# Two histograms of node numbers, split at 64 instead of 128

**Trace summary.** The page is one execution under the profiler, slowest core; times in us unless marked ns, Lnnn a source line. Parts: engine busy times, 40 slices in busy tenths (PEclk is TensorE's granted clock), DMA queues, the critical chain, the costliest instruction groups (busy, mean ns, idle before and its releaser), DMA issues.

```text
span 2872.5 us, 50209 instructions
## 1 busy us (share of the span) xinstructions
PE 2348.0 (82%) x18212; PEld 1875.4 (65%) x18212; DVE 1984.7 (69%) x3882; ACT 1022.2 (36%) x1659; POOL 1506.5 (52%) x1546
## 2 busy tenths in 40 slices
PE   7786777777778999999999945778778777787887
PEld 6685666666667888888777735555555555555554
DVE  8897999999993443444555556777777777777775
ACT  0004666666661000000111134444444444444434
POOL 1282000000005774774777557777777777777740
PEclk9999999999999999999999967999999999999998
DMA  3015565565558998998777734666666666666663
GB/s 86 7 23 147 213 237 219 219 234 214 227 221 308 341 339 319 328 346 317 273 255 265 248 103 130 207 202 204 198 204 196 198 203 203 207 197 205 197 188 114
DMA packets 248463, 613.41 MB, mean 214 GB/s; under 512 B 66956, under 2 KB 176614, under 8 KB 220784
## 3 DMA queue, kind: packets, MB, share of 16 engines
q1 hardware_dynamic: 164160, 391.07, 39.5%
q0 software_dynamic: 62976, 155.91, 17.7%
q10 hardware_dynamic: 21168, 64.23, 6.3%
HBM read 512.91 MB, written 99.02 MB: 213 GB/s over the span
## 4 chain that ended last, share of the span: by engine, by line
PE 46%; ACT 20%; DVE 12%; issue 9%; POOL 6%; DMA 4%; ACTq 3%; DVEq 0%; SPq 0%; POOLq 0%
PE acc L1758 18%; PE pair L1812 7%; ACT r_l L845 6%; DVE sc L1308 4%; PE acc L1698 4%; ACT r_zq L789 4%; PE pair L1829 4%; POOL r_oh L702 4%; PE psA L1636 3%; ACT r_l L847 3%; POOL r_rows L713 3%; DVE r_rows L1306 2%; ACTq L772 2%; PE pair L1718 2%; PE pair L1848 1%
## 5 line engine op out<-in xcount | busy, mean ns | idle before, releaser
L713 POOL DMA_INDIRECT r_rows<-kv_tab,idx_cur x882 | 837.2, 949 | 302.0 <-issue 300.5
L1758 PE MATMUL acc<-r_zq,r_rows 128*128 128x256 f16 x5733 | 656.8, 273 | 8.2 <-DMA r_rows<-adj 4.4
L702 POOL DMA_INDIRECT r_oh<-z_tab,src_all x540 | 528.6, 979 | 226.0 <-issue 165.9
L1758 PEld LDWEIGHTS acc<-r_zq,r_rows 128*128 128x128 bf16 x5733 | 563.1, 98 | 88.8 <-issue 15.2
L1812 PE MATMUL pair<-r_zq,r_l 128*128 128x128 f32 x1764 | 237.5, 289 | 161.2 <-DVE r_rows L1306 90.9
L1829 PE MATMUL pair<-r_oh,r_w 128*128 128x512 bf16 (+1 forms) x1716 | 365.3, 368 | 0.0
L789 ACT CAST r_zq<-pair 128x784 bf16<-128x784 f32 x392 | 306.1, 837 | 163.5 <-PE pair L1718 162.9
L694 POOL DMA_DIRECT2D z_tab<-r_zq x49 | 26.5, 542 | 614.3 <-DVE r_zq L1087 614.3
L1812 PEld LDWEIGHTS pair<-r_zq,r_l 128*128 128x128 f32 x1764 | 214.8, 197 | 194.6 <-DVE r_rows L1306 111.1
L1886 PE MATMUL acc<-r_rows,r_oh 128*128 128x136 f32 x1764 | 226.4, 289 | 85.7 <-DVE r_rows L1320 85.7
L1886 PEld LDWEIGHTS acc<-r_rows,r_oh 128*128 128x128 f32 x1764 | 218.1, 198 | 106.8 <-issue 106.6
(11 more groups left out here) (229 smaller groups left out, 3480.1 us busy)
## 6 DMA issues: line engine op xcount, KB each, us to landing
r_rows<-adj SPq DMA_DIRECT2D x117, 1568.0 KB
adj<-r_zq SPq DMA_DIRECT2D x49, 1568.0 KB, 5.4
r_oh<-adj SPq DMA_DIRECT2D x132, 512.0 KB, 4.3
r_rows<-in_edge_attr ACTq DMA_DIRECT2D x49, 1152.0 KB, 5.6
r_tab<-drow_tab SPq DMA_DIRECT2D x49, 576.0 KB, 4.3
r_rows<-kv_tab,idx_cur POOLq DMA_INDIRECT x882, 2.8
r_oh<-z_tab,src_all POOLq DMA_INDIRECT x540
r_rows<-adj SPq DMA_DIRECT2D x12, 640.0 KB, 4.5
```

Source lines behind the costliest of these rows:

```text
L702: pool.indirect_dma_start(zrows[:, n % 2, k, :], None, z_tab[t], bass.IndirectOffsetOnAxis(ap=src_all[:, w, k:k + 1], axis=0)).then_inc(s_ ...
L713: pool.indirect_dma_start(rows[:, w.mod(2), k * D2:(k + 1) * D2], None, kv_tab, bass.IndirectOffsetOnAxis(ap=idx_cur[:, w.mod(2), k:k + 1] ...
L1758: m = mm(acc[:, G % 2, 0:D2], lhs, rhs, start=(s == 0), stop=(s == steps - 1))
```

**Timings so far.**

| what | value |
|---|---|
| median of 3 runs | 2880.45 us (2879.47 to 2881.59) |
| profiled execution, its own time | 2874.24 us |
| span of the profiled execution | 2872.5 us |
| TensorE, busy share of the span | 82% |
| VectorE, busy share of the span | 69% |
| ScalarE, busy share of the span | 36% |
| GpSimd, busy share of the span | 52% |
| TensorE line 1636 (the products), share of the chain that ended last | 3% |

**Computes.**

```
src, dst: int32, 106250 node numbers each, 0 to 6249
def _segment_sum(src, seg, n):
    return jax.ops.segment_sum(src, seg, n)
def _scatter_add(tgt, idx, src, axis=0):
    return tgt.at[idx].add(src)
```

**Modification.** Both histograms split a node number at 64: the low part has 64 values and the high part 98. The weights have 64 columns, the streamed side has 98, and the PSUM result is 64x98. After each histogram VectorE copies this result to SBUF, and two f32 products join its even and odd columns into 128 rows and 49 columns: one with the first 64 rows of the identity, one with the identity shifted by 64 columns (upper_half), a new constant of GpSimd. The iota has 98x34 values a partition instead of 128x34.

```diff
@@ -43,6 +43,8 @@
 TILES8 = [(a, min(a + 8, K)) for a in range(0, K, 8)]
 NT = len(TILES8)
 CREDIT = 2
+HL = P // 2
+HH = 2 * NW
 L1_STEPS = 3
 
 
@@ -247,15 +249,15 @@
...
-        rep, at = carve(r_st, 0, (P, HJ), BF16)
+        rep, at = carve(r_st, 0, (HH, HJ), BF16)
         pack, at = carve(r_st, at, (NCH, BR, 2 * ROW), I32, CB)
-        packf, _ = carve(r_st, P * HJ // 2, (NCH, BR, 2 * ROW), F32, CB)
+        packf, _ = carve(r_st, HH * HJ // 2, (NCH, BR, 2 * ROW), F32, CB)
...
-        hlo, at = carve(r_rows, 0, (2, P, HJ), BF16)
-        hhi, at = carve(r_rows, at, (2, NW, HJ), BF16)
+        hlo, at = carve(r_rows, 0, (2, HL, HJ), BF16)
+        hhi, at = carve(r_rows, at, (2, HH, HJ), BF16)
...
@@ -360,6 +362,8 @@
         std_h = sb("std_h", [P, 1])
         rstd_h = sb("rstd_h", [P, 1])
         ident = sb("ident", [P, P])
+        upper_half = sb("upper_half", [HL, P])
+        halves = sb("halves", [HL, 2, HH])
         ident16 = sb("ident16", [P, P], BF16)
         wbase = sb("wbase", [P, NW])
         minus_p = sb("minus_p", [P, 1])
...
@@ -645,16 +649,18 @@
         def _(pool):
             pool.sem_inc(s_free, CREDIT)
             small = dict(channel_multiplier=0, allow_small_or_imprecise_dtypes=True)
-            nc.gpsimd.iota(rep[:, :, :], pattern=[[1, P], [0, HJ]], base=0, **small).then_inc(s_const, 1)
+            nc.gpsimd.iota(rep[:, :, :], pattern=[[1, HH], [0, HJ]], base=0, **small).then_inc(s_const, 1)
             nc.gpsimd.memset(X[:, NW - 1, :], 0.0).then_inc(s_const, 1)
             nc.gpsimd.memset(ident[:, :], 0.0).then_inc(s_const, 1)
+            nc.gpsimd.memset(upper_half[:, :], 0.0).then_inc(s_const, 1)
             nc.gpsimd.memset(tri[:, :], 1.0).then_inc(s_const, 1)
             nc.gpsimd.memset(upper[:, :], 1.0).then_inc(s_const, 1)
             nc.gpsimd.memset(empty[:, :], -1).then_inc(s_const, 1)
-            pool.wait_ge(s_const, 6)
+            pool.wait_ge(s_const, 7)
             nc.gpsimd.affine_select(out=ident[:, :], in_=ident[:, :], compare_op=ALU.not_equal, fill=1.0,
                                     base=0, pattern=[[-1, P]], channel_multiplier=1).then_inc(s_const, 1)
-
+            nc.gpsimd.affine_select(out=upper_half[:, :], in_=upper_half[:, :], compare_op=ALU.not_equal, fill=1.0,
+                                    base=HL, pattern=[[-1, P]], channel_multiplier=1).then_inc(s_const, 1)
             nc.gpsimd.affine_select(out=tri[:, :], in_=tri[:, :], compare_op=ALU.is_gt, fill=0.0,
                                     base=0, pattern=[[BN, WB]], channel_multiplier=-1).then_inc(s_const, 1)
             nc.gpsimd.affine_select(out=upper[:, :], in_=upper[:, :], compare_op=ALU.is_gt, fill=0.0,
@@ -955,17 +961,17 @@
             def split_nodes(i, flat):
                 dve.wait_ge(s_edges, 16 * (i + 1))
                 f = flat[0:EP, :]
-                setup(V.tensor_scalar(flat_i[0:EP, :], f, 7, None, ALU.arith_shift_right))
+                setup(V.tensor_scalar(flat_i[0:EP, :], f, 6, None, ALU.arith_shift_right))
                 setup(V.tensor_copy(hi16[0:EP, i, :], flat_i[0:EP, :]))
-                setup(V.tensor_scalar(flat_i[0:EP, :], f, P - 1, None, ALU.bitwise_and))
+                setup(V.tensor_scalar(flat_i[0:EP, :], f, HL - 1, None, ALU.bitwise_and))
                 setup(V.tensor_copy(lo16[0:EP, i, :], flat_i[0:EP, :]))
 
             def histogram(i):
                 def onehots(col, par):
-                    V.tensor_tensor(hlo[0:EP, par, :, :], lo16[0:EP, i, col].unsqueeze(1).to_broadcast([EP, P, HJ]),
+                    V.tensor_tensor(hlo[0:EP, par, :, :], lo16[0:EP, i, col].unsqueeze(1).to_broadcast([EP, HL, HJ]),
+                                    rep[0:EP, 0:HL, :], ALU.is_equal).then_inc(s_hoh, 1)
+                    V.tensor_tensor(hhi[0:EP, par, :, :], hi16[0:EP, i, col].unsqueeze(1).to_broadcast([EP, HH, HJ]),
                                     rep[0:EP, :, :], ALU.is_equal).then_inc(s_hoh, 1)
-                    V.tensor_tensor(hhi[0:EP, par, :, :], hi16[0:EP, i, col].unsqueeze(1).to_broadcast([EP, NW, HJ]),
-                                    rep[0:EP, 0:NW, :], ALU.is_equal).then_inc(s_hoh, 1)
                 h0 = i * HSTEPS
                 if i == 0:
                     onehots(slice(0, HJ), 0)
@@ -984,7 +990,9 @@
             split_nodes(0, flat_d)
             histogram(0)
             dve.wait_ge(s_hmm, HSTEPS)
-            V.tensor_copy(indeg[:, :], psA[:, 0:NW]).then_inc(s_ind, 1)
+            V.tensor_copy(halves[:, 0, :], psA[0:HL, 0:HH]).then_inc(s_hcp, 1)
+            dve.wait_ge(s_hjn, 1)
+            V.tensor_copy(indeg[:, :], psA[:, 2 * P:2 * P + NW]).then_inc(s_ind, 1)
             dve.wait_ge(s_off, 1)
             V.tensor_scalar(first_i[:, :], psB[0:1, 64:64 + NW], float(E - CHUNK), None, ALU.min).then_inc(s_first, 1)
             V.tensor_copy(off_i[:, 0:NW], psB[0:WB, 64:64 + NW]).then_inc(s_first, 1)
@@ -1019,9 +1027,11 @@
             dve.wait_ge(s_nover, 1)
             V.tensor_copy(n_over[:, :], psB[0:1, 160:161]).then_inc(s_case, 1)
             dve.wait_ge(s_hmm, 2 * HSTEPS)
+            V.tensor_copy(halves[:, 1, :], psA[0:HL, P:P + HH]).then_inc(s_hcp, 1)
+            dve.wait_ge(s_hjn, 2)
 
             V.tensor_scalar(clip[:, 0, :], indeg[:, :], 1.0, None, ALU.max).then_inc(s_histd, 1)
-            V.tensor_scalar(clip[:, 1, :], psA[:, 64:64 + NW], 1.0, None, ALU.max).then_inc(s_histd, 1)
+            V.tensor_scalar(clip[:, 1, :], psA[:, 3 * P:3 * P + NW], 1.0, None, ALU.max).then_inc(s_histd, 1)
             dve.wait_ge(s_histd, 2)
             setup(V.reciprocal(inv_cnt[:, :], clip[:, 0, :]))
             V.tensor_copy(clip[:, 0, 0:1], clip[:, 0, 0:1]).then_inc(s_clip, 1)
@@ -1626,14 +1636,14 @@
 
 
             def histogram(i):
-                at = i * 64
+                at = i * P
                 h0 = i * HSTEPS
 
                 def step(t, n, first=False, last=False):
                     par = t % 2
                     pe.wait_ge(s_hoh, n)
                     for j in range(HJ):
-                        m = mm(psA[:, at:at + NW], hlo[0:EP, par, :, j], hhi[0:EP, par, :, j],
+                        m = mm(psA[0:HL, at:at + HH], hlo[0:EP, par, :, j], hhi[0:EP, par, :, j],
                                start=(first and j == 0), stop=(last and j == HJ - 1), skip_group_check=True)
                     m.then_inc(s_hmm, 1)
                 step(h0, 2 * h0 + 2, first=True)
@@ -1642,6 +1652,10 @@
                         step(h0 + t, j * 4 + 2 * (h0 + t) + 2)
                 for t in (HSTEPS - 2, HSTEPS - 1):
                     step(h0 + t, 2 * (h0 + t) + 2, last=(t == HSTEPS - 1))
+                pe.wait_ge(s_hcp, i + 1)
+                joined = psA[:, (2 + i) * P:(2 + i) * P + NW]
+                mm(joined, ident[0:HL, :], halves[:, i, 0::2], start=True, stop=False)
+                mm(joined, upper_half[:, :], halves[:, i, 1::2], start=False, stop=True).then_inc(s_hjn, 1)
             pe.wait_ge(s_const, N_CONST)
             histogram(0)
             pe.wait_ge(s_ind, 1)
```

More of the change, by code:

```diff
@@ L428, in build @@
         s_be = sem("be_spread"); s_fold = sem("l3_folded"); s_foldc = sem("l3_fold_copied")
-        s_hoh = sem("hist_onehots"); s_hmm = sem("hist_products"); s_ind = sem("indegree_copied")
+        s_hoh = sem("hist_onehots"); s_hmm = sem("hist_products"); s_hcp = sem("hist_half_rows_copied"); s_hjn = sem("hist_halves_joined"); s_ind = sem("indegree_copied")
         s_tot = sem("window_totals"); s_totc = sem("window_totals_copied"); s_off = sem("offsets_summed")
@@ L490, in build @@
                  (X[0:LAST, NW - 1, :], A["x"][(NW - 1) * P:N, :])]
-        N_CONST = 12
+        N_CONST = 14
         TP1, TC1, MM1, VAR1, H1 = 3 * NW, 3 * NW, NW, 2 * NW, NW
```

**Forecast.** VectorE was taken to set the pace, TensorE close behind: 13.3 us saved over 50 steps, up to 18 us with less idling, joins costing about 0.75 us twice, start returning about 1 us; likeliest 15 us less, 2865.5 us, range 2860 to 2873.

**After the run.** Slower: a run takes 4.3% more time than it did.

| | before | changed |
|---|---|---|
| median | 2880.84 us (2879.47 to 2881.59, 4 runs) | 3005.33 us (3002.52 to 3008.34, 4 runs) |
| profiled execution, its own time | 2874.24 us | 3003.86 us |
| span of the profiled execution | 2872.5 us | 3002.1 us |

The changed kernel is slower: the ratio is 1.0433, with a 95% interval of 1.0415 to 1.0451, or 124.5 us between the medians.

A forecast was written before the change was run, and what follows sets the result against it.

The forecast's parts named there:

- The pace of a product: Histogram products on TensorE: 90 ns read as the weight load's pace, so 64 weight columns should make a product shorter.
- Its fallback: Histogram products on TensorE: at worst a product keeps about the same total of columns, 162 against 177.
- The load of fewer columns: Weight loads of the histogram products: 64 columns instead of 128 should shorten a product; the slower case had equal load cost.
- The worst case it named: Histogram products: 64-column load costs as much as 128, stream not overlapped; 120 ns a product, some 2915 us; slower 0.07.
- The forecast of 1.29 + 1.89 us a step: VectorE's two one-hot tiles per histogram step: about 3.18 us, 0.27 us less per step, 13.3 us over 50 steps.
- The joins: End of each histogram: a PSUM copy and a pair of small f32 products, with hand-overs about 0.75 us, twice.
- The start: Before the first histogram: the first iota of 6.1 us shrinks by a quarter; less new constants, about 1 us back.
- The way to the end: From both histograms, on the chain, to the kernel's end: nearly all of the gain was expected to reach the end.

**Why the prediction was wrong.**

The main cause of the 124.5 us: a product takes 173.8 ns instead of some 90 ns, since it streams 98 columns instead of 49, and these lie 68 bytes apart in memory, at about 1.77 ns a column (173.8 / 98). TensorE ran at its lower clock level, 1.2 GHz, in the histograms of both kernels, as far as the traces show. Two stretches of 850 products grew from 85.4 and 85.5 us to 147.7 us each, together by 124.6 us. With the weights back at 128 columns and the stream left at 98, a product took 176.4 ns and the kernel 3012.09 us. With the weights left at 64 columns and the 98 streamed columns laid next to each other, a product took 113.8 ns.

- **The pace of a product (the step that failed).** The prediction held that 90 ns is too long for a stream of 49 columns and read it as the pace of the weight load, so that half the weight columns would make a product shorter. The runs turn this round. With the stream doubled from 49 to 98 columns and the 128 weight columns kept, a product went from 90 to 176.4 ns; the stream of such spread columns is the slow part. What the prediction left out is their distance: products of the first layer with 196 columns only 4 bytes apart come every 163.5 ns at the same clock level, 0.83 ns a column. At that price 49 columns would take 41 ns (an estimate), and 90 ns would indeed be too long; at 1.77 ns they take 87 ns. Its fallback, 162 columns in all instead of 177, adds up two things that overlap.
- **The load of fewer columns.** The prediction took a load of 64 columns to cost less than one of 128, or in the worst case the same. It costs more: with the stream cut to 49 columns, or laid together, a product with 64 weight columns takes 113.8 ns, one with 128 takes at most the 90 ns of the kernel before. So even without the slow stream a step of 34 products needs 34 x 113.8 ns = 3.87 us, more than the 3.42 us that a step took before (85.4 us for 25 steps). That the load is what these 113.8 ns are is argued, as it is what the two cases have in common. The Trainium skill, "TensorE: Matmul & The Clock Gate", section "Weight-path perf modes — Fast Weight Load (FWL) and DoubleRow", says that the fast weight load is on when there are 128 weights of a type other than FP32; these numbers agree, but no run tried this reason alone. Another reason left is the distance, as 113.8 / 64 = 1.78 ns a column is just the price of a streamed column 68 bytes apart.
- **The worst case it named.** A load at full price behind the stream gave 120 ns a product and 2915 us; the 30 ns that this leaves for the stream stand on no row. Load and stream don't add up: with 98 streamed columns a product took 174 ns with 64 weight columns and 176.4 ns with 128, with 49 it took 113.8 and 90 ns. The product takes the longer of the two, and the stream alone was far longer than that sum.
- **VectorE.** The forecast of 1.29 + 1.89 us a step was met (1292 and 1886 ns). It brought nothing, since VectorE then idled 129.9 us waiting for TensorE. TensorE's 34 loads had taken 3.07 us a step beside VectorE's 3.44 us, so the gain could be no larger than TensorE allowed, and TensorE's side was the one that had only been guessed.
- **The joins** cost 1.43 us each on the chain, where about 0.75 us was forecast: a copy, two pairs of f32 passes of 0.66 and 0.44 us, and a second copy. The start came 1.3 us earlier, where about 1 us was forecast.
- **The way to the end.** That what the histograms gain or lose reaches the end held: the load of the edge rows landed 127.4 us later and the span was 129.6 us longer. Of the last 2.2 us some 0.75 us lie in the first 22 products of the first layer (4.84 us instead of 4.09 us), since the clock rose later in them; the rest stays open, and the runs of the changed kernel differ by more than that (3002.52 to 3008.34 us). That the 124.6 us of the products come so close to the 124.5 us between the medians is partly chance, as the two profiled spans differ by 129.6 us.

**What to carry to other kernels.**

Before columns are moved from the weights to the stream of a product, find out which of the two sets its pace: if a product of few columns is slow, look at how far apart they lie in memory. Relief for one of two nearly full engines is worth at most what the other can follow. A weight tile of fewer columns isn't always a cheaper one, so compare its load with the wide one's in the same layout first. And where the trace has no clock record, read the clock level from a product of the same form whose level is on record.

**What the runs showed of the hardware.**

- Streamed bf16 columns 68 bytes apart took 1.77 to 1.80 ns each at the lower clock level (173.8 and 176.4 ns for 98), and 49 of them about the same a column (90 ns a product, where the load of 128 columns may also have had a part). Columns 4 bytes apart took 0.83 ns each at the same level (163.5 ns for 196). Next to each other they took at most 1.16 ns (113.8 ns for 98, where the 64-column load set the pace). The Trainium skill, "SBUF — State Buffer", section "Door 1: The DMA port swizzle (why `[64,N]` ≈ `[32,N]`)", says that an access which moves on to another 16-byte line pays a penalty; the direction agrees (0.83 against 1.77 ns). No distance between 4 and 68 bytes was tried, and no run shows what such columns take at the upper clock level.
- A load of 64 bf16 weight columns, 68 bytes apart, limited products to one every 113.8 ns in two different kernels, at the lower clock level, if the load is what they have in common. How fast it is with the columns together stays open, since the stream hid it.
- VectorE paid for its strided writes: the same tile of 125x3332 elements took 15.88 us instead of 1.89 us when each element went 196 bytes on from the last, and the one of 125x2176 took 9.96 us instead of 1.29 us at 128 bytes. Laying the columns together on the writer's side cost far more than TensorE gained by it (3550.4 and 3294.08 us instead of 3005.33 us).
- TensorE's clock did not rise in the histograms: after 147.7 us of nothing but such products the f32 products of 128 columns 2 us later still took 421 ns, the time of the lower level. It rose at 370.9 us, while the f32 products of the first layer ran.
